# Spreading an edge's tile numbers to all partitions: a 16-bit TensorE product in place of a broadcast load

**Profiler page.** One profiled execution on the slowest core, in us unless ns is written; L12 is line 12 of the kernel. 1 busy time (PEld: TensorE's weight loads), 2 busy tenths in 40 slices (PEclk: granted clock), 3 DMA queues, 4 the chain that ended last, 5 costly groups with the idle time before them and its releaser, 6 DMA issues.

```text
span 11347.8 us, 217788 instructions
## 1 busy us (share of the span) xinstructions
PE 8209.6 (72%) x56538; PEld 7317.2 (64%) x56539; DVE 6769.8 (60%) x15646; ACT 3719.3 (33%) x7526; POOL 4935.6 (43%) x4705
## 2 busy tenths in 40 slices
PE   4699970776977878764898977878779765666563
PEld 3466650676967867754798967868669655555553
DVE  5576750356555555565464597695785975555555
ACT  0122210412504306114401545546446343333333
POOL 0677767154172360540053062260450636565652
PEclk7555555898998998986999999999999987777776
DMA  8666669784965866962996997997979954444455
GB/s 330 186 200 194 199 170 18 250 211 126 326 176 179 267 171 242 370 205 53 280 390 248 340 333 246 344 337 255 334 262 326 332 179 131 125 129 124 129 124 68
DMA packets 1830030, 2527.05 MB, mean 223 GB/s; under 512 B 523348, under 2 KB 1053110, under 8 KB 1829498
## 3 DMA queue, kind: packets, MB, share of 16 engines
q1 hardware_dynamic: 1292060, 1275.33, 36.3%
q0 software_dynamic: 318912, 1049.17, 28.9%
q10 hardware_dynamic: 218909, 200.87, 6.5%
HBM read 1640.52 MB, written 955.49 MB: 229 GB/s over the span
## 4 chain that ended last, share of the span: by engine, by line
PE 25%; issue 12%; DVE 6%; ACT 4%; another core or an unknown queue 3%; SPq 2%; DMA 1%; DVEq 1%; ACTq 0%; POOL 0%; POOLq 0%
PE ps L803 9%; PE ps L820 8%; PE ps L823 2%; SPq L590 2%; PE ps L843 2%; PE ps L845 1%; DVE gath L1450 1%; ACT gath L1068 1%; ACT onehot L1078 1%; ACT big L1204 1%; ACT gath L1094 1%; DVE gath L1522 0%; PE ps L834 0%; ACT onehot L1082 0%
## 5 line engine op out<-in xcount | busy, mean ns | idle before, releaser
L706 POOL DMA_INDIRECT gath<-msg_units,unit_at_d x2176 | 2290.0, 1052 | 3731.1 <-DMA msg_units<-gath 2700.9
L820 PE MATMUL ps<-onehot,gath 128*128 128x125 f32 x18224 | 2627.7, 298 | 915.7 <-issue 399.2
L820 PEld LDWEIGHTS ps<-onehot,gath 128*128 128x128 f32 x18224 | 2354.5, 207 | 1180.3 <-issue 899.3
L803 PE MATMUL ps<-big,onehot 125*128 x19584 | 2269.7, 278 | 491.7 <-DVE onehot L1425 451.9
L803 PEld LDWEIGHTS ps<-big,onehot 125*128 125x128 f32 x19584 | 2227.3, 193 | 536.8 <-issue 531.3
L1425 DVE TENSOR_SCALAR onehot<-row_b,part 125x512 f32<-125x512 uint8 x2448 | 1188.0, 486 | 1175.0 <-PE ps L803 1126.3
L1049 ACT ACTIVATE gath<-ps 128x512 f32<-128x512 f32 x2448 | 1461.9, 597 | 1294.2 <-PE ps L803 1174.4
L1443 DVE TENSOR_TENSOR onehot<-iota,node_d 128x500 f32<-128x500 f32 x2176 | 1465.0, 674 | 200.7 <-issue 173.2
L716 POOL DMA_INDIRECT big<-kv_table,src_at x1088 | 1096.3, 1008 | 892.6 <-DVE gath L1538 417.0
L1457 DVE TENSOR_TENSOR big<-big,ps 128x125 f32 x2448 | 688.7, 281 | 874.6 <-PE ps L820 598.1
L678 POOL DMA_INDIRECT rec<-big,idx_ring x832 | 971.3, 1167 | 375.9 <-issue 278.5
(11 more groups left out here) (216 smaller groups left out, 9284.5 us busy)
## 6 DMA issues: line engine op xcount, KB each, us to landing
msg_units<-gath SPq DMA_DIRECT2D x2176, 256.0 KB, 4.8
big<-ea_units SPq DMA_DIRECT2D x1088, 256.0 KB
row_b<-node_row_s ACTq DMA_DIRECT2D x544, 256.0 KB, 5.2
ea_units<-rec SPq DMA_DIRECT2D x16, 4352.0 KB
rec<-gath SPq DMA_DIRECT2D x272, 256.0 KB, 6.7
big<-rec SPq DMA_DIRECT2D x272, 256.0 KB
big<-in_attr_t SPq DMA_DIRECT2D x208, 256.0 KB
rec<-big SPq DMA_DIRECT2D x1, 43296.0 KB, 153.9
```

The source lines that it names most:

```text
L706: pool.indirect_dma_start(att_slot(q) if way == "attr" else gath[:, q, :], None, units, bass.IndirectOffsetOnAxis(ap=unit_at[w][:, g:g + 1 ...
L803: ins = pe.matmul(ps[:, r, c], onehot[0:NT, r, c], big[0:NT, ds(at_[q] + NA * NODES_PAD, D)], start=True, stop=True)
L820: ins = pe.matmul(ps[:, RING + r, 0:NT], x, hots[:, r, j, :], start=j == 0, stop=j == UNIT - 1)
```

**Old kernel.**

- measured time: 11342.94 us, median of 3 (11334.91 to 11344.44)
- the profiled execution: 11349.52 us, span 11347.8 us
- TensorE, VectorE, ScalarE, GpSimd busy over the span: 72%, 60%, 33%, 43%
- mean granted TensorE clock over the span: 0.815
- loads of keys (L545): 208, first 250.3 us, last 1630.2 us
- record stage, 500 to 700 us: TensorE, VectorE, ScalarE, GpSimd busy: 186.41, 142.06, 43.70, 144.94 of 200 us
- traffic, 600 to 1200 us: 118.24 MB, 197 GB/s

**Computes.**

```python
src, dst = edge_index
for i in range(L):                                   # network 0; 1, 2 and 3 are of the same kind
    agg = jax.ops.segment_sum(x[src], dst, num_segments=N)
    ...
msg = jax.nn.relu(x[src] + ea)                       # network 2, ea = silu(edge_attr_16 @ We + be)
Eh = edge_attr_128 @ WE                              # network 3
score = K[src] * Q[dst] / sqrt(dh) * Eh
```

**Modification.** The key row becomes two rows of 16-bit floats, the dst tile and the src tile. SyncE loads [2, 512] of them. TensorE multiplies them by a [2, 128] weight, whose first row is 64 and whose second is 1, into PSUM bank 1: every one of the 128 rows of the result holds the 512 keys. This product for group g + 1 stands behind group g's last product and waits for the load and for VectorE to have read bank 1 for group g. VectorE's ranking reads PSUM bank 1 (float32) in place of the SBUF copy (uint16). In "buckets" a block of keys takes one more copy on ScalarE and one more store.

```diff
-        key_row = nc.dram_tensor("key_row", [E_PAD], U16).ap()
+        key_row = nc.dram_tensor("key_row", [2, E_PAD], BF16).ap()
...
-        key_b = part_of_big([P, RING, PER * P // 2]).bitcast(U16)
+        key_r = part_of_big([2, RING, PER * P // 2]).bitcast(BF16)
+        key_w = part_of_big([2, P // 2]).bitcast(BF16)
...
# SyncE, each group
-                        sp.dma_start(key_b[:, q, :], key_row[cols].partition_broadcast(P)).then_inc(key_in[q], 16)
+                        sp.dma_start(key_r[:, q, :], key_row[:, cols]).then_inc(key_in[q], 16)
...
# TensorE, scatter
+                def keys(g, q, trip, fresh):
+
+                    pe.wait_ge(key_in[q], 16 * (trip + 1))
+                    if not fresh:
+                        pe.wait_ge(ranked, g)
+                    pe.matmul(ps[:, 1, :], key_w, key_r[:, q, :], start=True, stop=True).then_inc(keys_spread, 1)
...
                         pe.matmul(ps[:, 6 + r, :], a16_t[:, q, :], a16_w.rearrange("p k d -> p (k d)"), start=True, stop=True)\
                           .then_inc(rec_mm, 1)
+                        if not (last_lap and q == RING - 1):
+                            keys(g + 1, (q + 1) % RING, i + (q + 1) // RING, False)
                 pe.wait_ge(loaded, 16 * (5 + PER))
+                keys(0, 0, 0, True)
...
# ScalarE, buckets, each of 7 blocks
-                    act.activation(keys_t[0:w, b % 2, :], ps[0:w, 1 + b % 2, 0:P], ACT.Copy)
+                    act.activation(keys_t[0:w, b % 2, 0, :], ps[0:w, 1 + b % 2, P:2 * P], ACT.Copy)
+                    act.activation(keys_t[0:w, b % 2, 1, :], ps[0:w, 1 + b % 2, 0:P], ACT.Copy)
...
# VectorE, buckets
+                ch.link(dve.memset(key_w, 1.0))
+                dve.memset(key_w[0:1, :], KEY_D).then_inc(keys_made, 1)
...
# VectorE, scatter, each group
-                        dve.wait_ge(key_in[q], 16 * (i + 1))
+                        dve.wait_ge(keys_spread, g + 1)
                         for k in range(PER):
-                            last = dve.scalar_tensor_tensor(same[:, k, 0:(k + 1) * P], key_b[:, q, 0:(k + 1) * P],
+                            last = dve.scalar_tensor_tensor(same[:, k, 0:(k + 1) * P], ps[:, 1, 0:(k + 1) * P],
                                                             bucket[:, ds(g * PER + k, 1)], earlier[:, (PER - 1 - k) * P:],
                                                             ALU.is_equal, ALU.mult, accum_out=rank_e[:, k:k + 1])
```

More of the change, by code:

```diff
@@ L64 @@
 MAGIC = 12582912.0
+KEY_D = 64.0
 BLK = 2 * NT
@@ L362, in program @@
             .rearrange("p (r t k b) -> p r t k b", r=2, t=2, k=HB)
-        keys_t = gath[:, 0, 0:P].bitcast(U16).rearrange("p (b e) -> p b e", b=2)
+        keys_t = gath[:, 0, 256:256 + 2 * P].bitcast(BF16).rearrange("p (b t e) -> p b t e", b=2, t=2)
         dst_tiles_t = gath[:, 0, P:P + P // 2].bitcast(U8).rearrange("p (b e) -> p b e", b=2)
@@ L407, in program @@
         placed, rec_mm, rec_ready = sem("placed"), sem("rec_mm"), sem("rec_ready")
+        keys_spread = sem("keys_spread")
         att_in, att2_in, key_in, rec_out = sems("att_in"), sems("att2_in"), sems("key_in"), sems("rec_out")
@@ L533, in scatter @@
                     sp.dma_start(a16_w[k * (A16 + 1):(k + 1) * (A16 + 1), k, :], A["ea_w"]).then_inc(loaded, 16)
-                sp.wait_ge(keys_out[0], 32 * 4)
-                sp.wait_ge(keys_out[1], 32 * 3)
+                sp.wait_ge(keys_out[0], 48 * 4)
+                sp.wait_ge(keys_out[1], 48 * 3)
                 def trip(i, first):
@@ L728, in buckets @@
             def buckets(n):
-                pe.wait_ge(keys_made, 1)
+                pe.wait_ge(keys_made, 2)
                 for b in range(-(-COLS // P)):
@@ L733, in buckets @@
                         pe.wait_ge(keys_kept, b - 1)
-                    pe.transpose(ps[0:w, 1 + b % 2, 0:P], bucket[:, b * P:b * P + w], ident[:, :])
+                    pe.transpose(ps[0:w, 1 + b % 2, 0:P], tile_f["s"][:, b * P:b * P + w], ident[:, :])
                     pe.transpose(ps[0:w, 1 + b % 2, P:2 * P], tile_f["d"][:, b * P:b * P + w], ident[:, :])\
@@ L978, in buckets @@
                     if b >= 2:
-                        act.wait_ge(keys_out[b % 2], 32 * (b // 2))
-                    act.activation(keys_t[0:w, b % 2, :], ps[0:w, 1 + b % 2, 0:P], ACT.Copy)
+                        act.wait_ge(keys_out[b % 2], 48 * (b // 2))
+                    act.activation(keys_t[0:w, b % 2, 0, :], ps[0:w, 1 + b % 2, P:2 * P], ACT.Copy)
+                    act.activation(keys_t[0:w, b % 2, 1, :], ps[0:w, 1 + b % 2, 0:P], ACT.Copy)
                     act.activation(dst_tiles_t[0:w, b % 2, :], ps[0:w, 1 + b % 2, P:2 * P], ACT.Copy).then_inc(keys_kept, 1)
@@ L983, in buckets @@
                     cols = slice(b * P * P, b * P * P + w * P)
-                    act.dma_start(key_row[cols].rearrange("(c p) -> c p", p=P), keys_t[0:w, b % 2, :])\
-                       .then_inc(keys_out[b % 2], 16)
+                    for t in range(2):
+                        act.dma_start(key_row[t, cols].rearrange("(c p) -> c p", p=P), keys_t[0:w, b % 2, t, :])\
+                           .then_inc(keys_out[b % 2], 16)
                     act.dma_start(dst_tile_row[cols].rearrange("(c p) -> c p", p=P), dst_tiles_t[0:w, b % 2, :])\
@@ L1274, in buckets @@
                                                      ALU.mult, ALU.add))
-                dve.scalar_tensor_tensor(bucket, tile_f["d"], 64.0, tile_f["s"], ALU.mult, ALU.add).then_inc(keys_made, 1)
+                dve.scalar_tensor_tensor(bucket, tile_f["d"], KEY_D, tile_f["s"], ALU.mult, ALU.add).then_inc(keys_made, 1)
+                ch.link(dve.memset(key_w, 1.0))
+                dve.memset(key_w[0:1, :], KEY_D).then_inc(keys_made, 1)
                 def trip(i, first):
```

**Estimate beforehand.** TensorE was taken to bind the record stage at the low clock, with GpSimd close behind: 208 x 0.47 = 98 us, less some 10 us where GpSimd binds, gave 11430 us, 8 times in 10 between 11345 and 11475.

**After the run.** The kernel now needs 1.3% more time.

The changed kernel takes 11485.82 us, median of 6 runs (11477.01 to 11502.17), against 11343.69 us for the kernel before in the same comparison: ratio 1.0127, 95% interval 1.0114 to 1.014, 142 us slower. The profiled run has a span of 11484.8 us. The whole loss lies in the record stage: the last of its 832 scatters starts at 1667.6 us before and at 1805.2 us after, and some 9680 us follow it in both.

The account below looks back on a forecast made before the run.

Parts of the forecast that it names:

- TensorE binds, so its 0.47 us product adds 98 us: Record stage: TensorE, 6.27 us of records in a 6.38 us group, binds; 208 products of 0.47 us add 98 us.
- The prediction's way to the other side: Record stage: denser TensorE stream or its new place lifts the clock for good, run ends 50 us earlier; faster chance 0.17.
- The wait for the ranking is normally past, so it costs nothing: Record stage: VectorE, 70% busy, has normally finished ranking when TensorE reaches the new product; no time added.
- The ranking in PSUM costs 0.05 to 0.1 us an instruction, and nothing in the sum: Record stage: VectorE's four rank instructions perhaps take 0.05 to 0.1 us more each reading PSUM; no term in the sum.
- GpSimd's scatters hold the period near 6.2 us: Record stage: when TensorE is quicker, GpSimd's four scatters, nearly 6 us a group, fit as the floor near 6.2 us.
- Nothing back for the removed load: Record stage: dropping the keys' broadcast load saves nothing; DMA engines at 0.64, VectorE idled 0.0 us before ranking.
- the likeliest case: Record stage: no lasting rise of the granted clock from 0.50 to 0.54; slower by over 0.2%, chance 0.71.

**Why the prediction missed.**

The prediction was 11430 us, between 11345 and 11475, 87 us slower from a full TensorE. The kernel got 142 us slower, at 11486 us. The direction was right; the reason was wrong.

**The main cause** is the place that the ranking reads, and a hand-over between TensorE and VectorE comes second. With only the mask of VectorE's ranking moved to PSUM in the kernel before, without any product or new wait, the run took 11522.7 us where the kernel before took 11432.0, ratio 1.0077. In the sum below the move is 77 to 84 us of the 142. The first step of the path is seen in the traces: with one operand in PSUM the ranking no longer holds up GpSimd's scatters. Those that run beside the ranking alone have a mean of 1268 ns before, 52 of 104 over 1.1 us, and 960 ns after, none of 104 over 1.1 us. They then go out in longer unbroken rows, one every 1.27 us: 274 of 338 scatters start within 1.4 us of the one before, where 232 of 374 did. That this pace costs time is made likely by a GpSimd memset of 0.34 us behind each scatter: it took the kernel with the mask moved from 1.0077 to 1.0018, and the changed kernel from 1.009 (in another comparison 1.0127) to 1.0033. Where the pace is paid was seen in the kernel with the mask moved. SyncE, which had waited 96 of 600 us for others in the kernel before, waited 0.3 us, and TensorE waited 63.5 us for the attribute loads that SyncE sends. With the memsets SyncE waited 111 us and TensorE did not wait for those loads.

**TensorE binds, so its 0.47 us product adds 98 us: this step failed.** The product was sized about right: its records are 0.57 us, and groups in which TensorE is held up by nobody start 6.49 us apart where they started 5.98 us apart (905.24 to 911.22 us before), 0.5 us more. But TensorE was not full. The sum of records (6.27 us of a 6.38 us period) counts overlapping records twice; counted once, TensorE was busy 551.7 of 600 us. The distance of 5.98 us against the mean of 6.38 shows about 0.4 us of waiting in each group. With the product alone the kernel took 11361.7 us where the kernel before took 11340.6, 21 us more, and with the product twice 11394.0 us, 53 us more. Not all of the rest went into gaps. The prediction's way to the other side, a denser TensorE stream that moves the granted clock up, came true in small: from 400 to 1600 us the clock was 0.53 before, 0.55 with the product alone and 0.56 with it twice, and the old products' records fell from 6.23 to 6.03 and 5.90 us a group. In the changed kernel it stayed at 0.52. The Trainium skill, page "TensorE: Matmul & The Clock Gate", section "Wait — 56ns, not 53.3ns?", gives 426.7 ns from start to start for 512 columns at the lower clock, by which the product would be an estimate of 89 us if nothing hid it; the trace's 0.5 us step is near it, and the price paid of 21 us is not.

**The wait for the ranking is normally past, so it costs nothing: this step failed.** With the product and both waits, but the ranking still from SBUF, the kernel took 11408.7 us, 47 us above the product alone. In the changed kernel the product waits for the ranking in 43 of 85 groups, 57.1 us of 600. The loop has one PSUM bank for the keys: a late signal to VectorE comes back to TensorE as idle time.

**The ranking in PSUM costs 0.05 to 0.1 us an instruction, and nothing in the sum: a wrong price in the wrong place.** The instructions went from 538 to 543 ns, and the move cost 77 to 84 us. The prediction did not ask what the operand's move does to another engine. The longer scatters of the kernel before (1.91 us beside 0.96) were a visible sign that GpSimd was being held up. The Trainium skill, page "SBUF — State Buffer", section "Who interferes with whom", says that a VectorE instruction with two inputs in SBUF contends with a GpSimd instruction that reads SBUF, and one with at most one SBUF input, outside the modes that use both port pairs, does not. The runs agree as to the ranking (1268 ns against 960 ns beside it). They agree as to an added 128x512 instruction of the ranking's kind with two SBUF inputs as well: the 62 scatters that met it had a mean of 1135 ns, the others 974 ns. They do not for every instruction with two SBUF inputs: beside the one-hot comparison alone, 48 scatters of the changed kernel had a mean of 960 ns.

**GpSimd's scatters hold the period near 6.2 us: this reading failed.** Quicker scatters came with a longer period in every kernel that had them, 7.06 us in the changed one, and more work on GpSimd made it shorter, 6.78 us.

**Nothing back for the removed load: right.** Put back, the load left the kernel at 11492.6 us, within the spread of 11485.8, though the DMA share of the stage had fallen from 0.64 to 0.52. The clock stayed nearly where it was, as the likeliest case had it.

**The whole sum**: product 21 us, its two waits 47 us, the operand in PSUM with the load gone 77 us (84 us with the load put back); together 145 us over the 11340.6 us of the kernel before in that comparison, 142 us by the comparison of the change itself. That the three terms come near the whole is by construction, as the last is what is left. Its size alone, 91 us in the kernel before, is from another chip.

What stays open: how a row of scatters slows SyncE, and by what path the changed kernel pays. In the changed kernel TensorE waits for the ranking and not for loads. Late signals from TensorE are not the answer by themselves: ScalarE waited for one 33 times in 94 groups of the kernel before, 43 times in 85 of the changed one and 38 times in 88 with the memsets, and was late by 5.0, 4.6 and 4.5 us in the mean. The memsets did not take them away and the kernel still got faster. What delays these signals is not known. The memsets also spread the scatters' traffic, which was not separated from the rows on GpSimd itself, and they were not tried in the kernel before alone, where they might help too.

**What to carry to other kernels.**

Moving an operand from SBUF to PSUM can change a third engine's pace: look at the durations of GpSimd's indirect DMAs beside VectorE's two-input instructions before pricing the move by the instruction itself. Look at those that overlap the instruction, as a mean over all hides them. An engine that is 98% busy by the sum of its records may still have room: compare the distance between starts of one line in a free group with the mean period. A hand-over through one buffer between two engines turns a late signal into idle time on both; two buffers would be the thing to try, and no run here tried them.

**What the runs showed of the hardware that was not expected.**

- A GpSimd memset of 128x256 (0.34 us) behind each of 832 indirect DMAs made the changed kernel faster: ratio 1.0033 in place of 1.009.
- Of 832 indirect DMAs in the kernel before, 266 took over 1.1 us, all beside a ranking instruction with two SBUF inputs; beside the same instruction alone with one input in PSUM none of 104 did.
- In a row of unbroken indirect DMAs SyncE took 5.73 us for four loads that at 914.22 us took 1.52 us. In the same stretch ScalarE went on 4.6 us after the end of the TensorE record it waited for; such waits are as long in the kernel before.
- A 16-bit product of 512 columns at 1.2 GHz, 0.57 us by its records, cost 0.1 us a group (21 us over 208) when nobody waited for it, part of it given back by a granted clock of 0.55 in place of 0.53.
